# A graph layer's edge messages: the sum of gathered rows and edge attributes moves from VectorE to PE in layer 0, and one more tile a turn is fetched by columns

**Trace summary.** The page is one execution under the profiler, slowest core; times in us unless marked ns, Lnnn a source line. Parts: engine busy times, 40 slices in busy tenths (PEclk is TensorE's granted clock), DMA queues, the critical chain, the costliest instruction groups (busy, mean ns, idle before and its releaser), DMA issues.

```text
span 3739.0 us, 72987 instructions
## 1 busy us (share of the span) xinstructions
PE 2288.2 (61%) x11195; PEld 1914.9 (51%) x11196; DVE 1840.3 (49%) x16430; ACT 1916.1 (51%) x11738; POOL 2768.2 (74%) x2940
## 2 busy tenths in 40 slices
PE   3565556566556555565565666665766766665666
PEld 2443444444444444344365656665666656665565
DVE  5454545454455545455444444444544444454454
ACT  4454545464555546455454545544644555464554
POOL 7777777777777777777477777777777777777775
PEclk8665666566666666666556656556655666666666
DMA  4222222222222222222122222322322222222322
GB/s 118 66 62 60 63 65 63 61 64 66 63 62 63 65 63 62 63 66 63 43 77 70 77 72 73 82 69 73 82 73 77 77 73 77 73 82 64 82 77 56
DMA packets 237463, 260.61 MB, mean 70 GB/s; under 512 B 134348, under 2 KB 145580, under 8 KB 236944
## 3 DMA queue, kind: packets, MB, share of 16 engines
q1 hardware_dynamic: 129400, 135.75, 12.4%
q0 software_dynamic: 93824, 96.26, 11.8%
q10 hardware_dynamic: 13784, 24.83, 2.1%
HBM read 243.66 MB, written 12.93 MB: 69 GB/s over the span
## 4 chain that ended last, share of the span: by engine, by line
POOL 65%; issue 24%; DVE 4%; PE 3%; DVEq 2%; ACT 1%; POOLq 1%; DMA 0%; ACTq 0%; SPq 0%
POOL gat L415 65%; DVE turned L302 2%; PE sum_ps L591 1%; DVEq L295 1%; PE z_ps L670 1%; DVEq L300 1%; PE z_ps L603 1%; POOLq L312 0%; PE wide_ps L644 0%; DVEq L334 0%; DVE x_b L823 0%; DVE gat L832 0%; PE z_ps L613 0%; DVE hot L773 0%; PE z_ps L623 0%
## 5 line engine op out<-in xcount | busy, mean ns | idle before, releaser
L415 POOL DMA_INDIRECT gat<-A_dram,idx x1480 | 1396.5, 944 | 491.8 <-issue 491.8
L415 POOL DMA_INDIRECT gat<-in_x,idx x1452 | 1370.8, 944 | 448.7 <-issue 442.3
L591 PE MATMUL sum_ps<-hot,msg 128*64 128x96 f32 (+1 forms) x6272 | 1014.3, 348 | 580.3 <-ACT msg L483 574.4
L302 DVE COPY turned<-nodes 64x1 f32 x14336 | 969.4, 149 | 716.4 <-issue 712.1
L591 PEld LDWEIGHTS sum_ps<-hot,msg 128*64 128x64 f32 (+1 forms) x6272 | 921.9, 214 | 677.5 <-ACT msg L483 667.4
L498 ACT ACTIVATE turned<-nodes 64x1 f32 x10752 | 1058.5, 186 | 342.1 <-issue 339.8
L670 PE MATMUL z_ps<-B_win,attr 97*128 97x64 f32 x3136 | 646.2, 394 | 435.5 <-ACT attr L540 435.4
L670 PEld LDWEIGHTS z_ps<-B_win,attr 97*128 97x128 f32 x3136 | 615.7, 302 | 472.9 <-ACT attr L540 259.3
L483 ACT ACTIVATE msg<-gat 128x512 f32<-128x512 f32 x392 | 246.2, 628 | 708.1 <-DVE gat L835 518.2
L773 DVE TENSOR_TENSOR hot<-dst_rel,wide_ps 128x768 f32<-128x768 f32 x392 | 367.5, 943 | 301.3 <-issue 301.3
L832 DVE TENSOR_TENSOR gat<-z_ps,gat 128x512 f32<-128x512 f32 x392 | 256.2, 653 | 488.9 <-PE z_ps L623 161.7
(11 more groups left out here) (83 smaller groups left out, 775.0 us busy)
## 6 DMA issues: line engine op xcount, KB each, us to landing
attr<-in_dst_row SPq DMA_DIRECT2D x196, 384.0 KB
attr<-in_ea SPq DMA_DIRECT2D x196, 256.0 KB
gat<-A_dram,idx POOLq DMA_INDIRECT x1480
gat<-in_x,idx POOLq DMA_INDIRECT x1452
idx<-in_src SPq DMA_DIRECT2D x395, 4.0 KB
B_win<-B_dram SPq DMA_DIRECT2D x196, 24.0 KB
x_b<-in_x ACTq DMA_DIRECT2D x15, 224.0 KB, 2.8
x_b<-x_dram ACTq DMA_DIRECT2D x15, 224.0 KB, 2.9
```

The source lines that it names most:

```text
L302: ins = copy(turned[:, SLOTS[u], e:e + 1], col)
L415: pool.indirect_dma_start(out=gat[:, u, j * D:(j + 1) * D], out_offset=None, in_=table[:, :], in_offset=bass.IndirectOffsetOnAxis(ap=idx[: ...
L591: mm = pe.matmul(sum_ps[u % 2][0:rows, 0:WIN], msg[:, u, j, 0:rows], hot[:, u, j, :], start=(j == 0), stop=(j == TILES - 1))
```

**Starting point.**

| what | value |
| --- | --- |
| median of three runs | 3741.77 us |
| the profiled execution, its own time | 3740.85 us |
| its span in the trace | 3739.0 us |
| GpSimd (POOL) busy | 2768.2 us, 74% |
| PE busy | 2288.2 us, 61% |
| VectorE (DVE) busy | 1840.3 us, 49% |
| ScalarE (ACT) busy | 1916.1 us, 51% |
| gathers of layer 0, of layer 1 | 1452, 1480 |
| chain that ended last | POOL 65%, issue 24%, DVE 4%, PE 3% |

**Task.**

```python
# layer 0: N = 12500 nodes, E = 200000 edges sorted by dst, 64 features
msg = relu(x[src] + edge_attr)
agg = segment_sum(msg, dst, N)
x   = layernorm(x + relu(((1 + eps) * x + agg) @ W.T + b))
# layer 1
m   = relu(concat([h[src], h[dst], e]) @ W1 + b1) @ W2 + b2
x   = layernorm(x + segment_sum(m, dst, N))
```

**Change tried.** In layer 0 PE accumulates the gathered rows onto the attributes in PSUM (`lift_rows`), ScalarE's ReLU reads PSUM, and VectorE has no `add_up`. The slots with a tile fetched by columns go from four (3 and 5 on VectorE, 4 and 6 on ScalarE) to five (2, 4 and 6 on VectorE, 3 and 5 on ScalarE), so that a turn has 51 gathers where it had 52. Layer 1 keeps its work.

```diff
-VEC_PICKED = ({3: (0, 0, 0, 1, 1, 1, 2, 2), 5: (2, 3, 3, 3, 3, 4, 4, 4)},
+VEC_PICKED = ({2: (0, 0, 0, 0, 1, 1, 1, 1), 4: (2, 2, 2, 2, 3, 3, 3, 3), 6: (4, 4, 4, 4, 5, 5, 5, 5)},
               {3: (0, 0, 0, 1, 1, 1, 2, 2), 5: (2, 3, 3, 3, 3, 4, 4, 4)})
-ACT_PICKED = ({4: (0, 0, 0, 1, 1, 1, 2, 2), 6: (2, 3, 3, 3, 4, 4, 4, 5)},
+ACT_PICKED = ({3: (0, 0, 0, 1, 1, 1, 2, 2), 5: (2, 3, 3, 3, 3, 4, 4, 4)},
               {6: (0, 0, 1, 1, 2, 2, 3, 3)})
...
             def turn0(k, t, m, own):            # ScalarE
                 for u in range(RING):
-                    relu(m, u)
+                    relu(m, u, z_ps[u % 2][:])
...
                 v, c = last_user(u, m)          # PE, lift_attr
-                pe.wait_ge(added[v], c)
+                pe.wait_ge(msg_made[v], c)
...
+            def lift_rows(m, u):
+                pe.wait_ge(gathered[u], m * (16 * TILES))
+                gathered_cols = tiles_gathered(0, u) * D
+                mm = pe.matmul(z_ps[u % 2][:, 0:gathered_cols], ident[:], gat[:, u, 0:gathered_cols],
+                               start=False, stop=True)
                 if u in PICKED[0]:
-                    mm = pe.matmul(z_ps[u % 2][:, gathered_cols:], ident[:], attr[:, u, gathered_cols:],
-                                   start=True, stop=False)
-                mm.then_inc(attr_up[u], 1)
+                    pe.matmul(z_ps[u % 2][:, gathered_cols:], ident[:], attr[:, u, gathered_cols:],
+                              start=True, stop=False)
+                    mm = lift_picked(m, u)
+                mm.then_inc(added[u], 1)
...
             def turn0(k, t, m, own):            # PE
                 lift_attr(m, 0)
                 for u in range(RING):
+                    lift_rows(m, u)
                     if u + 1 < RING:
                         lift_attr(m, u + 1)
                     segment_sums(m, u, D)
-                    if u + 1 in PICKED[0]:
-                        lift_picked(m, u + 1)
...
             def turn0(k, t, m, own):            # VectorE
                 make_hot(t, m, 0)
                 for u in range(RING):
-                    dve.wait_ge(gathered[u], m * (16 * TILES))
-                    dve.wait_ge(attr_up[u], m)
-                    add_up(0, u, m)
                     if u + 1 < RING:
                         make_hot(t, m, u + 1)
                     if u >= 1:
                         keep_sums(m, u - 1, cols)
-                    pick_columns(dve, dve.tensor_copy, VEC_PICKED, 0, t, u)
+                    pick_columns(dve, dve.tensor_copy, VEC_PICKED, 0, t, m, u)
```

More of the change, by code:

```diff
@@ L203, in build @@
         attr_in = ring_sem("attr_in")
-        attr_up = ring_sem("attr_up")
         picked_up = ring_sem("picked_up")
@@ L285, in window_start, with pick_columns @@
             return eng.snap(start, min_val=0, max_val=N_PAD)
-        def pick_columns(eng, copy, picked_here, layer, t, step):
+        def pick_columns(eng, copy, picked_here, layer, t, m, step):
             for u, steps in picked_here[layer].items():
@@ L292, in pick_columns @@
                         continue
+                    if c == 0:
+                        eng.wait_ge(added[u], m)
                     edges_of = range(c * CHUNK, (c + 1) * CHUNK)
@@ L477, in _, with relu @@
             ins.then_inc(sums_cleared, 1)
-            def relu(m, u):
+            def relu(m, u, z):
                 act.wait_ge(added[u], m + 1)
                 act.wait_ge(seg_done[u], m)
-                act.activation(msg[:, u, :, 0:D], gat[:, u, :].rearrange("p (j d) -> p j d", d=D),
-                               ACT.Relu).then_inc(msg_made[u], 1)
+                act.activation(msg[:, u, :, 0:D], z.rearrange("p (j d) -> p j d", d=D), ACT.Relu
+                               ).then_inc(msg_made[u], 1)
             def root(c):
@@ L501, in turn0 @@
                 for u in range(RING):
-                    relu(m, u)
-                    pick_columns(act, copy_column, ACT_PICKED, 0, t, u)
+                    relu(m, u, z_ps[u % 2][:])
+                    pick_columns(act, copy_column, ACT_PICKED, 0, t, m, u)
             def batch0(s, c, m):
@@ L547, in turn1 @@
                         make_hotT(t, own, u + 1)
-                    relu(m, u)
-                    pick_columns(act, copy_column, ACT_PICKED, 1, t, u)
+                    relu(m, u, gat[:, u, :])
+                    pick_columns(act, copy_column, ACT_PICKED, 1, t, m, u)
             def window_on(k):
@@ L610, in lift_attr @@
                 v, c = last_user(u, m)
-                pe.wait_ge(added[v], c)
+                pe.wait_ge(msg_made[v], c)
                 gathered_cols = tiles_gathered(0, u) * D
-                mm = pe.matmul(z_ps[u % 2][:, 0:gathered_cols], ident[:], attr[:, u, 0:gathered_cols],
-                               start=True, stop=True)
+                pe.matmul(z_ps[u % 2][:, 0:gathered_cols], ident[:], attr[:, u, 0:gathered_cols],
+                          start=True, stop=False)
[4 more added lines that the diff above has]
+                               start=False, stop=True)
                 if u in PICKED[0]:
-                    mm = pe.matmul(z_ps[u % 2][:, gathered_cols:], ident[:], attr[:, u, gathered_cols:],
-                                   start=True, stop=False)
-                mm.then_inc(attr_up[u], 1)
+                    pe.matmul(z_ps[u % 2][:, gathered_cols:], ident[:], attr[:, u, gathered_cols:],
+                              start=True, stop=False)
+                    mm = lift_picked(m, u)
+                mm.then_inc(added[u], 1)
             def lift_picked(m, u):
                 pe.wait_ge(picked[u], m)
-                pe.matmul(z_ps[u % 2][:, (TILES - 1) * D:TILES * D], turned[:, SLOTS[u], :], ident[0:D, 0:D],
-                          start=False, stop=True).then_inc(picked_up[u], 1)
+                return pe.matmul(z_ps[u % 2][:, (TILES - 1) * D:TILES * D], turned[:, SLOTS[u], :], ident[0:D, 0:D],
+                                 start=False, stop=True)
             def turn0(k, t, m, own):
@@ L679, in turn1 @@
                     if u in PICKED[1]:
-                        lift_picked(m, u)
+                        lift_picked(m, u).then_inc(picked_up[u], 1)
                 segment_sums(m, RING - 1, D + 1)
@@ L825, in residual_and_norm, with add_up @@
                 ins.then_inc(norm_made, 1)
[L828 to L831, removed]
+            def add_up(u, own):
+                gathered_cols = tiles_gathered(1, u) * D
+                if u in PICKED[1]:
+                    dve.wait_ge(picked_up[u], own)
                 ins = dve.tensor_tensor(gat[:, u, 0:gathered_cols], z_ps[u % 2][:, 0:gathered_cols],
                                         gat[:, u, 0:gathered_cols], ALU.add)
-                if u in PICKED[layer]:
+                if u in PICKED[1]:
                     ins = dve.tensor_copy(gat[:, u, gathered_cols:], z_ps[u % 2][:, gathered_cols:])
@@ L892, in turn1 @@
                     dve.wait_ge(B_spread[u], own + 1)
-                    add_up(1, u, m)
+                    add_up(u, own)
                     if u >= 1:
                         keep_sums(m, u - 1, cols)
-                    pick_columns(dve, dve.tensor_copy, VEC_PICKED, 1, t, u)
+                    pick_columns(dve, dve.tensor_copy, VEC_PICKED, 1, t, m, u)
                 keep_sums(m, RING - 1, cols)
```

**Predicted.** VectorE was to replace GpSimd as layer 0's limit: 28 x 62.1 + 14 x 10.7 = 1889 us against 1812 us, 77 us more, plus some 40 us for uncovered loads and PE waits. Predicted 3860 us, range 3800 to 3930.

**Outcome.** Run time went up by 6.5%.

The changed kernel takes 3985.86 us (median of four runs, 3985.08 to 3987.2), the kernel before 3741.69 us (four runs). The ratio is 1.0654, 95% interval 1.0636 to 1.0673: 244 us slower. The profiled execution has a span of 3983.2 us.

The account below looks back on a forecast made before the run.

Parts of the forecast that it names:

- the engine that takes over: Layer 0: VectorE, with a third tile of columns, needs 1889 us where GpSimd needed 1812 us, 77 us more.
- the ring: Between the layers: it can't hide VectorE's 77 us, since layer 1 starts only when VectorE's last batch is stored.
- the gain of the 28 saved gathers: Layer 0: one gather fewer in each of 28 turns would give 35 us back if GpSimd stayed the limit.
- the added matmuls and ReLU from PSUM: Layer 0: PE's added matmuls and ScalarE's read of PSUM fit in their idle time.
- the price of a chunk: VectorE, layer 0: 16 copies with register loads cost 1.82 us, so 24 chunks cost 43.6 us where 16 cost 29.1.
- the sum for a turn of VectorE: Layer 0: chunks, one-hots, kept sums, issue and a wait make 62.1 us a turn, against GpSimd's new 63.6 us.
- the wait for the last sums: VectorE's turn end, layer 0: wait for the last group's sums, not hidden behind columns, taken as 3.7 us.
- the price of a batch: VectorE's turn ends, layer 0: 17.2 us with a batch against 6.5 us without, 10.7 us more, 14 times.
- some 40 us: VectorE, layer 0: added for register loads that a removed add used to hide and for PE waits after a batch.
- The way to the other side: Layer 0 rival: VectorE's loads overlap better without gather waits, GpSimd stays the limit, 3707 us; chance of faster 0.08.

**Why the prediction had the right side and half the size.**

**What was right: the engine that takes over.** The forecast was that VectorE has too little room for a third tile of columns in layer 0 and becomes the pace in GpSimd's place, that one gather fewer a turn then brings nothing, and that the ring can't hide the difference. The main cause of the 244 us is that: eight more chunks of column copies a turn on VectorE (a chunk is 16 register loads and 16 copies). They bring its turn to 66.0 us, and to 80.7 us with a batch, where 51 gathers take GpSimd 63.6 us. With the add moved to PE but two tiles on VectorE as before, the kernel took 3740.8 us against 3747.9 us before. With the third tile but the add left on VectorE it took 4172.9 us. With one of the three tiles' copies left out of the changed kernel it took 3761.9 us. With the last tile's copies also moved into the steps that this left empty it took 3703.5 us against 3742.4 us before: the gain of the 28 saved gathers, forecast as 35 us, was there to be had.

**What was right: PE and ScalarE.** That the added matmuls and ReLU from PSUM fit into idle time is shown by the run with the add alone, where GpSimd started 802 gathers in 1000 us, as many as before, and again by the run at 3703.5 us, where PE and ScalarE had all five picked tiles.

**What was wrong: the price of a chunk.** The step that failed is the sum for a turn of VectorE, in two of its terms. The first is the chunk. The sum took 1.82 us for each of 24 chunks, the mean of the kernel before, 43.6 us a turn. They cost 2.00 us on average, 48.0 us a turn. From the first one-hot of layer 0 to its last kept sum the copies with their idle time take 815.4 us for 448 chunks before and 1343.7 us for 672 after: 528.3 / 224 = 2.36 us for each added chunk. The mean held first chunks of a step (VectorE's work for one slot) whose loads ran behind the add, the one-hot and the kept sum, with no idle time ahead of them; the change takes the add away and most of what it adds are chunks in the middle of a step, with 0.98 us or 1.3 us ahead of each. With the add moved alone, the same 16 chunks rose to 1.96 us. The price of one more was to be read from a chunk in mid-step, 2.08 us from start to start, and not from the mean; 16 chunks at 1.96 us and 8 at 2.08 us come to the 48.0 us. So the two halves weigh about the same: the old chunks lost the cover of the add, and the new ones never had it. A turn without a batch came to 66.0 us where 62.1 us were forecast: 3.9 us in each of 28 turns, 109 us. In the one from 1572.63 to 1638.64 us the chunks take 47.2 us, so 3.6 us of the 3.9 us are theirs; the wait for the last sums, taken as 3.7 us, took 4.2 us.

The Trainium skill, page "Perfetto Trace Analysis", section "Sequencer Loop", says that an engine's sequencer pushes engine instructions into a queue and executes control instructions itself. The traces agree as far as they show it: the first chunk has 0.27 us of idle time ahead of it behind one-hot and kept sum, and none behind add, one-hot and kept sum.

**What was wrong: the price of a batch.** This is the second term. It was taken as 10.7 us, the longer gap between two turns. In the changed kernel a turn with a batch (530.32 to 611.05 us) takes 80.7 us, 14.7 us more than one without. Most of the rest lies in the next turn: VectorE waits 2.4 us for the first sums, since PE was held by the batch until 553.7 us, and then shows 1.4 us of issue ahead of the next chunk, where other steps show 0.3 us.

```profile
530.32 0.25 DVE L804 TENSOR_TENSOR nodes<-sum_ps,nodes 64x96 f32 x1 [4.10 <-PE sum_ps L592]
...
561.07 0.25 DVE L804 TENSOR_TENSOR nodes<-sum_ps,nodes 64x96 f32 x1 [2.36 <-PE sum_ps L592]
562.71 1.11 DVE L303 COPY turned<-nodes 64x1 f32 x16 [1.39 <-issue]
```

In all it is 4.0 us at each of 13 batches, 52 us. The kernel before had a wait for PE behind its batch too, at the first add, and its trace showed it outside the gap that the forecast read:

```profile
624.30 0.69 DVE L832 TENSOR_TENSOR gat<-z_ps,gat 128x512 f32<-128x512 f32 x1 [7.41 <-PE z_ps L613]
```

The two add up. In layer 0, from the first one-hot to the last kept sum (the fourteenth batch comes behind it), the forecast's terms give 28 x 62.1 + 13 x 10.7 = 1878 us, the measured ones 28 x 66.0 + 13 x 14.7 = 2039 us, and the trace shows 2040.3 us (38.71 to 2079.04). The kernel before took 1798.1 us. The "some 40 us" that the forecast added for just these two things were a quarter of what they came to, 161 us.

**The way to the other side.** That VectorE's loads would overlap better, with GpSimd still the limit at 3707 us, didn't happen. With the loads left out the kernel took 3704.8 us, so the price that this rival named was the right one.

**What to carry to other kernels.**

The price of one more piece of work is what such a piece costs where it will stand, not the mean over those already there: a mean holds pieces that are hidden behind other work, and the change may remove that work. An engine that is busy 49% of the time can set the pace, so register loads, issue and waits that recur each turn belong in the sum of a turn, which is then held against the pace of the engine that sets it. When a turn comes near that pace, the place of the work in the turn counts too: the copies of one tile, moved into two steps that stood empty, were worth more than 50 us (3761.9 us against 3703.5 us).

**What the runs showed of the hardware that wasn't expected.**

- Sixteen copies of 64x1 from fixed columns take 1.05 us on VectorE, the same from register addresses with their loads 2.00 us on average, and 2.08 us or 2.46 us in mid-step. Copies of one column that follow each other start about (1.10 - 0.16) / 15 = 0.063 us apart, though one is recorded as 0.16 us long.
- The most occupied engine isn't the one to look at here. The Trainium skill, page "Perfetto Trace Analysis", section "Identifying the Most-Contended Engine", says to go by occupancy. The trace differs, and it decides: VectorE is busy 49% of the span in the changed kernel and sets the pace of layer 0, while GpSimd, the busiest engine at 69%, waits 137.9 us in 1000 for slots of the ring to come free.
